# A triangular solve cut in two, attention by quadrants, and a first convolution shared by two engines

**Trace summary.** One profiled execution on the slowest core, in us unless ns is written; L12 is line 12 of the kernel. 1 busy time (PEld: TensorE's weight loads), 2 busy tenths in 40 slices (PEclk: granted clock), 3 DMA queues, 4 the chain that ended last, 5 costly groups with the idle time before them and its releaser, 6 DMA issues.

```text
span 1299.2 us, 30380 instructions
## 1 busy us (share of the span) xinstructions
PE 1088.5 (84%) x13760; PEld 672.8 (52%) x13760; DVE 890.8 (69%) x1301; ACT 533.8 (41%) x840; POOL 193.6 (15%) x106
## 2 busy tenths in 40 slices
PE   3879867989999869899789999798888798777786
PEld 2534642557645447455457445475355574543454
DVE  6222579656899666898666898667997578963253
ACT  0236332534346543357443356343375413212252
POOL 2021303051030140020420110510300400000000
PEclk9989986989999999999999999999989898888999
DMA  6000000000000000000000000000000000000000
GB/s 245 9 9 1 2 10 9 3 1 3 10 9 2 3 16 3 9 9 2 2 17 3 9 1 3 17 3 2 1 1 3 16 3 2 1 3 16 0 1 16
DMA packets 5684, 15.20 MB, mean 12 GB/s; under 512 B 464, under 2 KB 3344, under 8 KB 5172
## 3 DMA queue, kind: packets, MB, share of 16 engines
q1 hardware_dynamic: 2496, 10.32, 2.1%
q10 hardware_dynamic: 3060, 2.95, 0.7%
HBM read 10.31 MB, written 2.95 MB: 10 GB/s over the span
## 4 chain that ended last, share of the span: by engine, by line
PE 61%; DVE 19%; ACT 10%; issue 5%; DMA 2%; POOL 1%; ACTq 1%; SPq 0%; DVEq 0%; POOLq 0%
PE fz L669 6%; PE pp L476 6%; DVE PdE L1479 4%; PE fz L550 4%; PE pp L471 4%; PE ff L485 4%; PE ff L476 4%; PE fz L684 3%; PE ff L471 3%; PE pp L466 3%; DVE U L1483 3%; PE fz L738 3%; PE fz L680 3%; PE ff L481 3%; PE pp L930 2%
## 5 line engine op out<-in xcount | busy, mean ns | idle before, releaser
L1479 DVE TENSOR_TENSOR PdE<-U,wkv 128x64 f32<-128x64 f32 (+28 forms) x174 | 132.5, 762 | 3.0
L1483 DVE TENSOR_REDUCE U<-PdE 128x32 f32<-128x64 f32 (+28 forms) x174 | 119.7, 688 | 6.0
L1732 POOL TENSOR_TENSOR arena<-arena,XN 128x960 f32<-128x960 f32 x24 | 58.7, 2464 | 391.3 <-DVE arena L1359 391.3
L969 ACT ACT_TABLE_LOAD x57 | 73.1, 1283 | 57.4 <-PE ff L481 24.3
L466 PE MATMUL pp<-prm 128*128 128x240 f32 x350 | 86.3, 399 | 10.1 <-DVE xcsq L1653 6.4
L476 PE MATMUL pp<-xn,prm 128*128 128x480 f32 x192 | 90.1, 618 | 4.6 <-DVE xn L1306 4.5
L466 PEld LDWEIGHTS pp<-prm 128*128 128x128 f32 x350 | 70.6, 207 | 29.6 <-issue 9.5
L1209 ACT ACTIVATE kx<-xcsq,prm 128x256 f32<-128x256 f32 (+1 forms) x192 | 76.3, 481 | 0.0
L1779 POOL TENSOR_TENSOR S<-S,PL 128x1024 f32<-128x1024 f32 x6 | 12.3, 2054 | 426.4 <-DVE S L1506 426.4
L550 PE MATMUL fz<-Xs,diag 32*32 32x240 f32 x1280 | 72.4, 371 | 0.0
L684 PE MATMUL fz<-arena,wkv 30*32 30x120 f32 x1536 | 68.5, 260 | 0.5 <-DVE arena L1443 0.5
(11 more groups left out here) (248 smaller groups left out, 2220.8 us busy)
## 6 DMA issues: line engine op xcount, KB each, us to landing
x<-x_in SPq DMA_DIRECT2D x12, 256.0 KB, 2.6
out<-kx ACTq DMA_DIRECT2D x18, 128.0 KB
prm<-params_in SPq DMA_DIRECT2D x1, 2156.0 KB, 7.7
wkv<-dft_in SPq DMA_DIRECT2D x1, 1792.0 KB, 17.0
prm<-params_in SPq DMA_DIRECT2D x1, 1636.5 KB, 11.3
wkv<-params_in SPq DMA_DIRECT2D x1, 1001.0 KB, 13.2
out<-kx ACTq DMA_DIRECT2D x6, 96.0 KB
prm<-params_in SPq DMA_DIRECT2D x1, 271.0 KB, 3.5
```

Source lines behind the costliest of these rows:

```text
L1479: tt_(prod.rearrange("p (e i) n -> p e i n", e=2), Ue[:, :, :, 0:t + 1], M1p[:, :, t, 0:t + 1].unsqueeze(2).broadcast_to([P, 2, HS, t + 1] ...
L1483: v.tensor_reduce(U[:, :, t], prod, AX, ALU.add).then_inc(s("u"), 1)
```

**Timings so far.**

- median of 3 runs (lowest to highest): 1306.93 us (1299.98 to 1307.29)
- profiled execution: its time, its span: 1300.99 us, 1299.2 us
- TensorE matmul busy: 1088.5 us, 84%, 13760 records
- VectorE busy: 890.8 us, 69%, 1301
- ScalarE busy: 533.8 us, 41%, 840
- GpSimd busy: 193.6 us, 15%, 106
- chain that ended last, by engine: TensorE 61%, VectorE 19%, ScalarE 10%, issue 5%

**Task.**

```python
# front end: smoothing, then a depthwise convolution of 32 taps, stride 4
x_strided = _depthwise_conv1d(x_smooth, w_temporal, stride=4, pad=0)
...
# recurrence over time, per head
def step(s, inp):
    q_, w_, k_, v_, a_, b_ = inp
    sa = einsum('bhij,bhj->bhi', s, a_)
    s = s * w_[:, :, None, :] + sa[..., None] * b_[:, :, None, :] + v_[..., None] * k_[:, :, None, :]
    return (s, einsum('bhij,bhj->bhi', s, q_))
...
# attention: its first axis is the batch, so at each time step the 16 sequences attend to each other
scores = einsum('bhtd,bhsd->bhts', qh, kh)
o = einsum('bhts,bhsd->bhtd', softmax(scores), vh)
t = relu(x @ W1.T + b1) @ W2.T + b2
gate = softmax(t @ head_signatures.T)      # one gate per token and head
out = (o * gate) @ Wo.T + bo
```

**Patch.** The solve runs rows 1 to 14, a product on TensorE carries their effect into rows 15 to 29 (mid0, mid1; VectorE adds it, w2_0, w2_1, and transposes, ut2), and rows 16 to 29 then take only rows from 15 on. In attention each quadrant of 32 partitions holds its own heads: keys are masked twice when they are copied from PSUM (not 8 times per tile), scores, values, gate logits and the product with the values are matmuls of 32 output rows in one quadrant, and one transposition per tile takes the place of up to four. Scores run up to two tiles ahead. In chunk 0 VectorE filters half of the batches of the convolution and TensorE the other half, by the way of later chunks. ORDER is written anew; in chunk 0 the projection stands ahead of the folding of weights. The fillers go from 261 to 158: by chunk from 88, 29, 20, 27, 38, 59 to 82, 11, 12, 10, 13, 30. Constants move in the parameter pack, and some buffers and semaphores are joined.

```diff
 FILL = {
-    "ln1_mean": (5, 0, 0, 1, 0, 0),
-    "ln1_var": (5, 0, 0, 0, 0, 0),
-    "lo": (8, 1, 0, 0, 3, 0),
-    "wa": (0, 0, 2, 2, 0, 5),
-    "k1": (3, 0, 0, 0, 0, 0),
...
-    "sc1": (1, 5, 4, 10, 6, 10),
-    "sc2": (11, 8, 0, 7, 19, 6),
-    "sc3": (1, 2, 4, 3, 2, 7),
...
+    "rk": (40, 10, 3, 7, 3, 3),
...
+    "av1": (0, 0, 0, 0, 0, 2),
+    "av2": (0, 0, 1, 0, 6, 1),
 }
...
+        REST = TC - HALF
+        mid = fz[:, 0:2, 0:B * 2 * REST].rearrange("p a (b e t) -> p a b e t", e=2, t=REST)
...
-                if c == 0:
-                    return
+                g = slice(0 if c else 4, 8)
+                acc = fz[:, 3, 0:8 * TC].rearrange("p (b t) -> p b t", t=TC)
                 for part in range(TAP_GROUPS):
                     yield f"taps{part}"
...
                     for k in range(part * KT // TAP_GROUPS, (part + 1) * KT // TAP_GROUPS):
                         for q in range(QUADS):
                             r = slice(32 * q, 32 * q + 32)
-                            last = mm(fz[r, 3, 0:8 * TC], diag[r, k, :],
-                                      Xs[r, :, k % STRIDE, k // STRIDE:k // STRIDE + TC],
+                            last = mm(acc[r, g, :], diag[r, k, :],
+                                      Xs[r, g, k % STRIDE, k // STRIDE:k // STRIDE + TC],
                                       start=(k == 0), stop=(k == KT - 1), skip_group_check=True)
                 last.then_inc(s("conv_ps"), 1)
...
             def late(c):
+                yield "mid0"
+                pe.wait_ge(s("ace"), c * 2 + 2)
+                pe.wait_ge(s("u_tok"), c * 2 + 1)
+                for a in range(2):
+                    if a == 1:
+                        yield "mid1"
+                    for q, b in units():
+                        r, k = slice(32 * q, 32 * q + 32), slice(32 * q, 32 * q + HALF)
+                        last = mm(mid[r, a, b, :, :], U_tok[k, a * B + b, :], M1r[k, :, HALF:, a * B + b],
+                                  start=True, stop=True, skip_group_check=True)
+                    last.then_inc(s("mid_ps"), 1)
...
                 pe.wait_ge(s("q_sb"), c * 2 + 2)
-                for i, (t0, n) in enumerate(TILES):
-                    last = mm(pp[0:n, 0, 16 * i:16 * i + 16], tsg[:, t0:t0 + n], w("sig", 64), start=True, stop=True)
+                for b in range(BLOCKS):
+                    for q in range(QUADS):
+                        last = mm(pp[32 * q:32 * q + 32, 0, 16 * b:16 * b + 16], tsg[:, 32 * b:32 * b + 32],
+                                  sig2[:, :, 2 * q:2 * q + 8], start=True, stop=True, skip_group_check=True)
                 last.then_inc(s("hl_ps"), 1)
 
-                def values(tiles):
-                    for i in tiles:
-                        t0, n = TILES[i]
+                def values(bank, blocks):
+                    for j, b in enumerate(blocks):
                         for k in range(2):
-                            last = mm(vq(i, n), xn[:, k, t0:t0 + n], w2("Wv1", k), start=(k == 0), stop=(k == 1))
+                            for q in range(QUADS):
+                                last = mm(pp[32 * q:32 * q + 32, bank, 64 * j:64 * j + 64], xn[:, k, 32 * b:32 * b + 32],
+                                          w2("Wv1", k).rearrange("p (h c) -> p h c", h=2)[:, :, 32 * q:32 * q + 32],
+                                          start=(k == 0), stop=(k == 1), skip_group_check=True)
                     last.then_inc(s("v1_ps"), 1)
 
                 yield "V1"
-                values((2, 3))
+                values(1, range(8, BLOCKS))
                 yield "V0"
-                pe.wait_ge(s("small_a"), c * 5 + 1)
-                values((0, 1))
+                pe.wait_ge(s("hl_sub"), c + 1)
+                values(0, range(8))
 
                 def scores(i):
-                    t0, n = TILES[i]
+
+                    nb = TILES[i][1] // 32
...
-                    pe.wait_ge(s("kx"), c * NT + i + 1)
-                    bank = pp[:, 1, :]
-                    mm(bank[0:n, :], indb[:, 0:n], negb[:, :].unsqueeze(1).broadcast_to([2, HEADS, 32]), start=True, stop=False, skip_group_check=True)
-                    for qd in range(n // 32):
+                    for q in range(QUADS):
+                        r, k = slice(32 * q, 32 * q + 32), slice(32 * q, 32 * q + 2)
+                        mm(pp[r, 1, 0:128 * nb], indb[k, :], negb[k, :].unsqueeze(1).broadcast_to([2, 4 * nb, 32]),
+                           start=True, stop=False, skip_group_check=True)
+                    for b in range(nb):
+                        cols = slice(32 * (4 * i + b), 32 * (4 * i + b) + 32)
                         for h in range(2):
-                            last = mm(bank[32 * qd:32 * qd + 32, h * 256:(h + 1) * 256],
-                                      q1[:, h, t0 + 32 * qd:t0 + 32 * qd + 32],
-                                      kx[:, h, :, 32 * qd:32 * qd + 32], start=False, stop=True,
-                                      skip_group_check=True)
+                            at = 128 * b + 64 * h
+                            for q in range(QUADS):
+                                r = slice(32 * q, 32 * q + 32)
+                                last = mm(pp[r, 1, at:at + 64], q1[r, h, cols], kx[r, h, :, cols],
+                                          start=False, stop=True, skip_group_check=True)
                     last.then_inc(s("sc_ps"), 1)
 
                 def av(i):
-                    t0, n = TILES[i]
+                    nb = TILES[i][1] // 32
...
-                    pe.wait_ge(s("PT"), c * NT + i + 1)
-                    for h in range(16):
-                        hp, hh = h // 2, h % 2
-                        r, at = 32 * (hp % 4), 128 * (hp // 4)
-                        last = mm(pp[r:r + 32, 0, at:at + n], Vx[0:n, i, hp, hh, :], PT[0:n, h, 0:n],
-                                  start=(hh == 0), stop=(hh == 1), skip_group_check=True)
+                    pe.wait_ge(s("P2"), c * NT + i + 1)
+                    for b in range(nb):
+                        for h in range(2):
+                            at = 128 * h + 32 * b
+                            for e in range(2):
+                                for q in range(QUADS):
+                                    r = slice(32 * q, 32 * q + 32)
+                                    last = mm(pp[r, 0, at:at + 32], Vx[r, 4 * i + b, h, e, :],
+                                              P2[i % 2][r, 4 * b + 2 * h + e, :],
+                                              start=(e == 0), stop=(e == 1), skip_group_check=True)
                     last.then_inc(s("av_ps"), 1)
 
                 for i in range(NT):
-                    yield f"sc{i}"
-                    scores(i)
-                    if i >= 1:
-                        yield f"av{i - 1}"
-                        av(i - 1)
-                yield f"av{NT - 1}"
-                av(NT - 1)
+                    if i < 2:
+                        yield f"sc{i}"
+                        scores(i)
+                for i in range(NT):
+                    if i + 2 < NT:
+                        yield f"sc{i + 2}"
+                        scores(i + 2)
+                    yield f"av{i}"
+                    av(i)
...
-                    half(k1, PB, ACT.Identity, s("k1b_sb"), h, col("bk", h))
+                    for e in range(2):
+                        last = a(kx[:, h, e, :], PB[:, h, :], ACT.Identity, bias=bkm[:, e, h:h + 1], scale=meo[:, e:e + 1])
+                    last.then_inc(s("k1b_sb"), 1)
...
-                def keys(i):
-                    t0, n = TILES[i]
-                    if i == 0:
-                        act.wait_ge(s("k1b_sb"), c * 2 + 2)
-                        upto(act, "out_dram", c * (16 * NT))
-                    else:
-                        act.wait_ge(s("sc_ps"), c * NT + i)
-                    for e in range(8):
-                        last = a(kx[:, :, e, 0:n], k1[:, :, t0:t0 + n], ACT.Identity, scale=col("head_mask", e))
-                    last.then_inc(s("kx"), 1)
-
-                yield "kx0"
-                keys(0)
...
-                    src, to = Xs[:, :, k % STRIDE, k // STRIDE:k // STRIDE + TC], Xc[:, :].rearrange("p (b t) -> p b t", t=TC)
+                    src, to = Xs[:, 0:4, k % STRIDE, k // STRIDE:k // STRIDE + TC], Xc[:, 0:4 * TC].rearrange("p (b t) -> p b t", t=TC)
...
             def late(c):
                 Ue = U[:, :, :].rearrange("p (e i) t -> p e i t", e=2)
-                for t in range(1, TC):
+                rows = [t for t in range(1, TC) if t != HALF]
+                for n, t in enumerate(rows):
+                    if t == HALF + 1:
+                        yield "utok1"
+                        dve.wait_ge(s("u"), (c * len(rows) + n) * 2)
+                        v.transpose(U_tok[:, :, :].rearrange("p u e -> p e u"), U[:, :, :]).then_inc(s("u_tok"), 1)
+                        for a in range(2):
+                            yield f"w2_{a}"
```

(177 more changed lines are left out.)

342 lines of the change are left out of this document (168 added, 174 removed).

**After the run.** The edit saved 2.9% of the run time.

The changed kernel takes 1267.4 us, median of 4 runs (1262.38 to 1274.39), against 1307.11 us: a ratio of 0.9705, 95% interval 0.9641 to 0.9769, 39 us less by that ratio. The profiled execution spans 1266.9 us, 32 us less than the one before (1299.2 us). Ratios and intervals are estimated from undisturbed (fast) executions alone, so they differ a little from the quotient of two medians.

What follows compares the result with a forecast made beforehand. TensorE was taken as nearly the bound between first and last chunk, VectorE only where the last chunks run out. Gains of 5 us in the middle, 20 and 12 at the end and 5 at the start sum to 42: 1265 us, range 1225 to 1310.

Steps and rivals of the forecast that it cites:

- VectorE loses 12 us per chunk in the solve and 8 us in transpositions: Per chunk on VectorE: solve rows and middle step 12 us less; one transposition per attention tile instead of four, 8 us less.
- TensorE gets 24 us of small matmuls more per chunk and 9 us of fillers less, 15 us net: TensorE per chunk: 8 us between halves, 11 weighting values, 4 to 6 other attention matmuls; fewer fillers return 9 in chunks 1-4.
- The strongest way to slower: Added records don't overlap by quadrants, TensorE takes 40 us more per chunk, time 1370 us; chance of slower 0.15.
- The middle gains 5 us and the end, from the last solve on, 32 us: Middle chunks: 0 to 2 us each, 5 in all; end: 20 us in the last solve, 12 us in the last attention.
- The start gives 5 us: Start of the kernel: half the convolution taps and the projection ahead of the folds give 5 us.
- the copies largely off the path: In attention, ScalarE loses most key copies, largely off the path; no separate size was given.

**Why the sum came out and its terms did not.**

The prediction gave 1265 us (1225 to 1310) and the kernel took 1267.4 us. The direction and the total were right. Two of its larger terms were wrong and partly offset each other, so that the total came this close is in part luck. The prediction's steps stand in bold below, behind the main cause, each with what became of it.

**The main cause.** The change relieves VectorE, and with it the wait on which TensorE's product with the attention values ends. Splitting the single transposition of a tile into four again, with all else kept, took 0.9943 of the time before against 0.9705 for the change, 31 of its 39 us; the solve in one piece again took 0.9864, 21 us. In both TensorE's idle time ahead of the product with the values, spent on VectorE's transposition, rose: from 8.4 us to 36.9 us and to 42.4 us. With ScalarE's key copies put back as well as the transpositions the kernel took 1.0086, 50 us more. The undone parts come to 69 us, more than the 39 us gained: with the solve, the transpositions and the copies all undone it took 1.0237. So the rest of the change (the matmul layout, the order, 103 fillers fewer, the first convolution) costs up to some 30 us net, which no run divides. From the other side, leaving six of eight key copies and up to three of four transpositions out of the kernel before took 0.9865, 18 us less: in the old order the relief of attention is worth less than the transpositions alone are in the new one.

**VectorE loses 12 us per chunk in the solve and 8 us in transpositions.** Right. With the solve in one piece VectorE was busy 805.1 us instead of 732.2, 12 us per chunk; four transpositions for one made it 780.4 us, 8 us per chunk. A solve row took 0.88 us (0.95 estimated) and the middle step 5 us: 2.0 us to transpose U, 1.9 us to add the product, 1.1 us to transpose back. The price of attention's transposition went by the length of its rows and not by partitions: 0.70 us for 32 partitions by 512 and for 128 by 512, 0.57 us for 128 by 384. The Trainium skill, "VectorE: DVE Perf Modes", section "The three transpose paths", says that VectorE's transposition works on 32x32 blocks, each for itself; the layout by quadrants asks for just that, and by that the trace agrees that one instruction can do all four.

**TensorE gets 24 us of small matmuls more per chunk and 9 us of fillers less, 15 us net.** The step that failed first: it priced the new matmuls at 30 to 35 ns a record, by the kernel's older bursts. Per chunk the product with the values took 5.1 us for 480 records, 10.6 ns each; before, 128 records (not 120) had taken 4.3 us, from 5.4 us for 160. The product between the halves took 4.0 us (8 forecast). Scores took 4.9 us for 240 records (4.4 us for 60 before, from 5.4 us for 73), values 5.7 us (4.0 us before), gate logits 1.2 us (1.1 us). The sum is 7 us added, not 24. One of the two older bursts streams 128 columns a record. The other streams 32, as the new product does, but in turns with records of 92, and still took 29 ns a record in the changed kernel; why the new one goes by at a third of that wasn't tried. TensorE's total stayed at 1089 us: the fillers' records went from 522, 125.9 us, to 316, 79.7 us, some 8 us per chunk. The strongest way to slower, that matmuls of different quadrants don't overlap, didn't happen: a column of the 480 records took 0.33 ns, a column of records over the full array 0.90 ns (13.8 us for 32 records of 480 columns). The Trainium skill, "TensorEngine Tiling (Array Packing)", section "Key Properties", has tiles operate independently and side by side; the trace agrees by that factor of 2.7.

**The middle gains 5 us and the end, from the last solve on, 32 us.** The second failure. In the two traces, which lie 32 us apart, the lead at the start of a chunk's solve grew from 6 us in chunk 0 to 18 us in chunk 5, 12 us where 5 were forecast, and the stretch from there to the end gave 14 us where 32 were. That TensorE is nearly bound in the middle was half right: the lead stood still from chunk 2 to chunk 4, and the kernel before without fillers was still busy 174.4 us of 200 there. But the halved solve counted early: with the solve in one piece the solve of chunk 2 opened 10 us later, and the last one no later than that. In the new order the transpositions counted too: with four of them the last solve opened 14 us later. Of the end, the stretch from the opening of the last solve to the last attention shrank by 10 us (20 forecast) and the last attention by 7 us, from 36.4 to 29.7 us (12 forecast). In that attention TensorE's small matmuls began with stops that wait for nothing the profile shows, 1.11, 1.31, 0.60 and 1.73 us on the chain, and its mean granted clock was 0.80 where it had been 0.95. The output behind it took 2 us more: its first product took 5.88 us at a granted clock of 0.59, and 3.49 us at 1.00 before.

**The start gives 5 us.** Right by the trace: the first solve opens 6 us earlier. No run undid the first convolution or the place of the folds alone.

**Left open.** How the cost of the rest divides: the mean granted clock fell from 0.945 to 0.918 with the change, and to 0.902 with its gains undone, and no run holds the clock fixed. And how much of the key copies' 19 us (50 less 31) belongs to where that run put them, two tiles ahead; the prediction had the copies largely off the path. Without the copies the undone parts still come to 52 us, 13 more than the gain.

**What to carry to other kernels.**

A busy share doesn't say where a relief will count. Undo one part at a time and compare the traces chunk by chunk: here the halved solve had given 10 of its 15 us by the third chunk's solve, the single transposition only 3 of its 27 us, and in the old order the relief of attention gave next to nothing before the fourth chunk's output. A layout in which the four quadrants hold the same kind of work lets VectorE do in one instruction what it did in four, and its price is counted on the engine that waits, not on the one relieved. A rate per record is not carried from one burst of small matmuls to another: records of 32 columns took 29 ns in one burst, where they alternate with longer ones, and 10.6 ns in another of the same kernel. The parts that gained were worth up to 69 us and the package 39 us.

**What the runs showed of the hardware.**

Records of 32 columns in four quadrants passed at 10.6 ns each, 21 ns for a float32 matmul of two records. The Trainium skill, "TensorE: Matmul & The Clock Gate", section "Wait — 56ns, not 53.3ns?", says that starts never come closer than about 25 ns however small the matmul. Counted over the four quadrants together the trace goes below that, and the measurement decides here. Counted for one quadrant it is a record in 42 ns (4 times 10.6), so no run here shows whether the floor holds within a quadrant.

Bursts of small matmuls often begin with stops of up to 2.2 us in which the profile shows nothing waited for. Those of the new bursts in the changed kernel (from TensorE's waits; the kernel before had 21.8 us of such stops of its small matmuls, at L742, L738 and L893):

```profile
PE pp L889 <- issue: 12.2, 10, 1.9
PE pp L937 <- issue: 8.6, 6, 2.2
...
PE pp L919 <- issue: 7.4, 5, 1.9
PE fz L749 <- issue: 4.3, 7, 1.2
```

With 11.9 us at L774 and L770 they come to 44.4 us. What makes them wasn't tried.
